# Graph layers and routed FFNs on one core: second-layer sums, both layer norms and the routing logits worked out node tile by node tile inside the last edge pass

## The chip, the core and the metric

The kernel runs on one core of one Trainium2 chip. The metric is the time of one execution in device microseconds (us). The core has TensorE (PE in the rows, PEld for its weight loads), VectorE (DVE), ScalarE (ACT), GpSimd (POOL) and SyncE (SP), each with its own instruction queue; SP and POOL are used here to issue DMAs, POOL the indirect ones. Engines wait for one another by semaphores.

## What is computed

A graph of 3125 nodes of 256 features, with 53125 typed edges sorted by target node (the code also copes with unsorted ones), goes through four blocks, each in the form x + block(layernorm(x)): an attention layer, a routed FFN with one expert per token, a relational graph layer pair, and a routed FFN with two experts per token. The change touches the end of the third block and the beginning of the fourth. From the reference:

```
def _rgcn_layer(x, W, b, src, dst, edge_type, num_nodes):
    xt = jnp.einsum('ni,rio->rno', x, W)
    msg = jax.nn.relu(xt[edge_type, src] + b)
    return jax.ops.segment_sum(msg, dst, num_segments=num_nodes)
h = _rgcn_layer(x, W0, b0, src, dst, edge_type, x.shape[0])
h = _rgcn_layer(h, W1, b1, src, dst, edge_type, x.shape[0])
...
logits = xt @ Wr + br                      # the fourth block, xt its input
top_p, top_idx = jax.lax.top_k(softmax(logits), 2)
mu = xt.mean(axis=-1, keepdims=True)
var = ((xt - mu) ** 2).mean(axis=-1, keepdims=True)
xn = (xt - mu) * jax.lax.rsqrt(var + LN_EPS)     # then an FFN per expert
```

After the second relational layer its sums are added to x (tensor X), x is normed (Y, the block's input, from which the 8 logits of each node come), and Y is normed again (Z, the FFN's input).

## The kernel before

Nodes are worked on in NT = 25 tiles of 128. Edges are worked on in tiles of 128, 16 tiles to a chunk (CK), and 26 chunks are run for sorted edges (SURE); 8 more stand behind a branch that is taken only for unsorted edges. The program is a row of stages. A stage is one block of instructions per engine; at its end the engines meet at a barrier and the stage's semaphores are cleared.

`edge_pass` runs twice. For each edge tile POOL gathers 128 rows of a table (`ep_ring<-rel_table,relI`, L1089) into a ring of 48 tiles; a slot is taken again once PE's products of the tile 48 before it are done. PE multiplies each tile with a 128x32 matrix of ones and zeros that DVE builds a chunk ahead (`ep_hot`, L1215), giving sums over a window of 32 nodes, four tiles to a PSUM bank (`ep_A`, L1184). ACT copies them (`ep_part`, L1136), PE turns them (`ep_B`, L1194), and DVE adds each window into the accumulator ACC, which holds features by nodes (L1247). The first run (layer 0) also works out, in the same chunks, the rows of the second layer's table from the node tiles whose sums are complete; a node tile counts as complete three chunks (LAG) after its number. The second run (layer 1) does nothing of that kind.

Then come three steps, one after another. `add_sums_stage` turns ACC back by PE (`as_ps`, L2014) and DVE adds it to X (L2021), 25 tiles. `router_stage(nc, g, 1)` starts with two calls of `layernorm`: 25 `bn_stats` (L345), a chain of seven small steps to the variance (L349 to L355), a square root on ACT, five small steps (L358 to L363), and 25 `tensor_scalar` (L367). While the second norm runs on DVE, PE turns the tiles of Y (`rt_t`, L1395), ACT copies them (L1416) and PE multiplies them with the gate weights (`rt_l`, L1401). DVE adds the gate's bias (L1446) and picks the two best experts from L1451 on; POOL then scatters the rows of Z to their experts' slots, after zero rows that SP wrote there at the start of the same stage (L1379, L1383). `experts_stage` and `combine_stage` follow.

## Time and profile before

| what | us |
|---|---|
| median of 3 runs | 3048.46 (3046.3 to 3048.89) |
| the profiled execution | 3047.59 |
| its span in the trace | 3045.8 |
| second edge pass, first to last gather issued | 1844.8 to 2363.5 |
| last sum of that pass starts | 2369.50 |
| sums added to X | 2375.13 to 2384.07 |
| two norms and the logits | 2385.46 to 2434.87 |
| choice of experts, then scatter | 2435.27 to 2516.9 |

The span is the profiled execution's own; some 1.8 us lie around it. Rows of the timeline give an instruction's start, its duration, its engine and line, what it writes and reads, and in brackets how long the engine was idle before it and what ended that; merged rows carry a count. A row of the view of stretches gives the busy time of PE, PEld, DVE, ACT and POOL (with counts), the granted clock of TensorE as a share, the DMA share and the GB/s.

### The profile page before, as it was taken

How to read it: one execution, taken by the hardware profiler on the slowest of the kernel's cores; microseconds unless marked ns; L12 is line 12 of the kernel's file. 1: busy time of each engine (PE TensorE's matmuls, PEld its weight loads, DVE VectorE, ACT ScalarE, POOL GpSimd, SP SyncE). 2: the span in 40 equal slices, each digit the busy share in tenths (PEclk: the TensorE clock that was granted, in tenths of full speed). 3: DMA queues.
4: the chain of work that ended last, by engine and by line, in shares of the span. 5: the costliest groups of instructions: out<-in, count | busy, mean ns of one | idle time of the engine just before them, and what ended most of it. 6: DMA issues, size and time to landing. Idle time of an engine off the chain costs nothing. (4 is left out here: it accounts for less than half of the span.)

```text
span 3045.8 us, 36918 instructions
## 1 busy us (share of the span) xinstructions
PE 1694.8 (56%) x9758; PEld 1179.7 (39%) x9758; DVE 1497.3 (49%) x4319; ACT 923.2 (30%) x2300; POOL 1399.1 (46%) x1479
## 2 busy tenths in 40 slices
PE   3466666662299509836565663333333506898970
PEld 2233333332288507713333331001100405888860
DVE  4466666658166585523333332222122615787863
ACT  1333333331055314411111111000000105777750
POOL 0577777720300220077777765777777050000016
PEclk9655555555599859958877775555555557999995
DMA  3344444421143114544555543333333415545544
GB/s 108 101 111 110 111 111 110 110 80 56 74 160 135 45 50 165 188 129 146 160 161 159 155 148 109 105 105 106 105 105 105 143 79 193 186 173 176 196 141 121
DMA packets 246374, 383.32 MB, mean 126 GB/s; under 512 B 48348, under 2 KB 188178, under 8 KB 245897
## 3 DMA queue, kind: packets, MB, share of 16 engines
q0 software_dynamic: 70704, 196.84, 22.1%
q1 hardware_dynamic: 175464, 184.22, 17.9%
q8 instruction: 71, 1.16, 0.2%
q14 instruction: 135, 1.11, 0.1%
HBM read 285.37 MB, written 96.18 MB: 125 GB/s over the span
## 5 line engine op out<-in xcount | busy, mean ns | idle before, releaser
L1089 POOL DMA_INDIRECT ep_ring<-rel_table,relI x832 | 789.5, 949 | 301.8 <-issue 298.8
L1247 DVE TENSOR_TENSOR ACC<-ACC,ep_B 128x64 f32 x832 | 184.8, 222 | 755.2 <-PE ep_B L1194 657.7
L712 POOL DMA_INDIRECT ga_ring<-h_table,srcI x416 | 406.7, 978 | 220.9 <-issue 220.9
L1184 PE MATMUL ep_A<-ep_ring,ep_hot 128*32 128x256 f32 x1664 | 199.2, 565 | 520.4 <-DMA ep_ring<-rel_table,relI 427.5
L1136 ACT ACTIVATE ep_part<-ep_A 128x256 f32<-128x256 f32 x208 | 79.7, 383 | 881.5 <-PE ep_A L1184 881.5
L1184 PEld LDWEIGHTS ep_A<-ep_ring,ep_hot 128*32 128x32 f32 x1664 | 41.0, 132 | 589.6 <-DMA ep_ring<-rel_table,relI 439.8
L1672 PE MATMUL ex_py<-ex_w_lo,ex_h_hi 128*128 128x256 f32 x720 | 213.5, 297 | 16.1 <-DVE ex_h_lo L1791 15.3
L1672 PE MATMUL ex_ph<-ex_x_lo,ex_w_hi 128*128 128x256 f32 (+1 forms) x592 | 188.3, 318 | 32.3 <-ACT ex_h_hi L1737 23.5
L1736 ACT ACTIVATE ex_hT<-ex_ph,ex_b1c 128x256 f32<-128x256 f32 (+1 forms) x296 | 154.3, 521 | 171.2 <-PE ex_ph L1674 170.4
L1673 PE MATMUL ex_py<-ex_w_hi,ex_h_lo 128*128 128x256 f32 x720 | 204.4, 284 | 0.0
L1674 PE MATMUL ex_py<-ex_w_hi,ex_h_hi 128*128 128x256 f32 x720 | 204.3, 284 | 0.0
L1791 DVE TENSOR_TENSOR ex_h_lo<-ex_hT,ex_h_hi 128x256 fp32r<-128x256 f32 (+1 forms) x296 | 142.3, 481 | 105.6 <-ACT ex_h_hi L1737 105.0
L1673 PE MATMUL ex_ph<-ex_x_hi,ex_w_lo 128*128 128x256 f32 (+1 forms) x592 | 184.3, 311 | 0.0
L1674 PE MATMUL ex_ph<-ex_x_hi,ex_w_hi 128*128 128x256 f32 (+1 forms) x592 | 183.5, 310 | 0.0
L1638 POOL DMA_DIRECT2D slots_out<-Y x19 | 13.8, 725 | 343.0 <-DVE Y L1802 329.7
L856 PE MATMUL ga_A<-ga_ring,ga_hot 128*32 128x264 f32 x832 | 115.3, 648 | 76.1 <-DVE ga_ring L945 73.0
L1194 PE MATMUL ep_B<-ident,ep_part 128*128 128x128 f32 x416 | 121.4, 388 | 58.7 <-ACT ep_part L1136 58.2
L1737 ACT ACTIVATE ex_h_hi<-ex_ph,ex_b1c 128x256 fp32r<-128x256 f32 (+1 forms) x296 | 153.9, 520 | 0.0
L1672 PEld LDWEIGHTS ex_py<-ex_w_lo,ex_h_hi 128*128 128x128 f32 x720 | 138.3, 192 | 29.7 <-DVE ex_h_lo L1791 27.9
L1673 PEld LDWEIGHTS ex_py<-ex_w_hi,ex_h_lo 128*128 128x128 f32 x720 | 138.6, 193 | 1.6
L1674 PEld LDWEIGHTS ex_py<-ex_w_hi,ex_h_hi 128*128 128x128 f32 x720 | 138.4, 192 | 0.0
L1638 POOL DMA_DIRECT2D slots_out<-Z x18 | 13.0, 723 | 271.5 <-DVE Z L1802 271.5
(348 smaller groups left out, 4113.2 us busy)
## 6 DMA issues: line engine op xcount, KB each, us to landing
Y<-in_L_ffn_W SPq DMA_DIRECT2D x30, 1024.0 KB
Z<-in_L_ffn_W SPq DMA_DIRECT2D x30, 1024.0 KB
rel_table<-rg_rows SPq DMA_DIRECT2D x25, 1024.0 KB
rel_table<-Z SPq DMA_DIRECT2D x25, 1024.0 KB
ep_ring<-rel_table,relI POOLq DMA_INDIRECT x832, 2.8
slots_in<-zrow SPq DMA_DIRECT2D x6, 2048.0 KB, 13.3
Y<-in_L_ffn_w SPq DMA_DIRECT2D x8, 1024.0 KB
Z<-in_L_ffn_w SPq DMA_DIRECT2D x8, 1024.0 KB
```

The source lines that it names most:

```text
L712: pool.indirect_dma_start(ring[:, k, :], None, g.Htab, bass.IndirectOffsetOnAxis(g.srcI[:, tile:tile + 1], axis=0)).then_inc(s_g[k // CK], 16)
L856: ins = nc.tensor.matmul(ps_A[k % 2][j * WIN:(j + 1) * WIN, 0:HROW], hot[:, s, t, :], ring[:, s * CK + t, :], start=True, stop=True)
L1089: pool.indirect_dma_start(ring[:, k, :], None, table, bass.IndirectOffsetOnAxis(g.relI[:, tile:tile + 1], axis=0)).then_inc(s_g[k // 4], 16)
L1184: ins = nc.tensor.matmul(ps_A[k % 2][j * WIN:(j + 1) * WIN, 0:D], hot[:, s, 4 * k + j, :], ring[:, s * CK + 4 * k + j, :], start=True, sto ...
L1194: ins = nc.tensor.transpose(ps_B[k % 2][:, j * P:(j + 1) * P], part[:, k % 2, j * P:(j + 1) * P], g.ident[:])
L1247: dve.tensor_tensor(acc, acc, b[:, :, j * WIN:(j + 1) * WIN], ALU.add).then_inc(s_acc, 1)
L1672: nc.tensor.matmul(out, left[0], right[1], start=first, stop=False)
L1673: nc.tensor.matmul(out, left[1], right[0], start=False, stop=False)
L1674: return nc.tensor.matmul(out, left[0], right[0], start=False, stop=last)
L1736: nc.scalar.activation(hT[:, c % 2, :], ps_h[c % 2][:, 0:B], func, bias=bias).then_inc(s_act, 1)
L1737: nc.scalar.activation(h_hi[:, c, :], ps_h[c % 2][:, 0:B], func, bias=bias).then_inc(s_hh, 1)
L1791: dve.tensor_tensor(h_lo[:, c, :], hT[:, c % 2, :], h_hi[:, c, :], ALU.subtract).then_inc(s_hl, 1)
```

## The change

A new function `last_edge_pass` takes the place of the second run of `edge_pass`, and what stood in `add_sums_stage` and in the first part of `router_stage(nc, g, 1)` is done in it. The node tiles are cut into six groups, ending at tiles 5, 10, 15, 20, 23 and 25. In chunk c PE first turns the sums of node tile c - 3 (`nodes`), and DVE adds them to X (`gain`) and takes their statistics (`stats`). When a group's last tile is there, DVE puts the group's two norms between the sums of the four quarters of this and the next chunk (`between`); PE turns its tiles of y in the next chunk (`turn`) and multiplies them with the gate weights in the one after (`logits`). What is left of the last two groups after the last chunk is in `last`. Before the pass SP copies X to DRAM (`x_saved`), on which DVE waits; then it loads the gate weights, on which PE waits, and writes the zero rows that the router stage wrote. A new `again_stage` does the whole work over for unsorted edges, from the saved X; for sorted ones each of four engines reads a flag and branches over it. `router_stage(nc, g, 1)` now begins with the choice of the experts. The first run of `edge_pass` only loses its switches.

```diff
+def last_edge_pass(nc, g):
+    CUTS = (0, 5, 10, 15, 20, 23, NT)
+    ends = lambda q: CUTS[q + 1] - 1 + LAG
+    def share(q, k):
+        return [t for t in range(CUTS[q], CUTS[q + 1]) if max(0, t - CUTS[q] - 1) == k]
...
+        def _(sp):
+            sp.dma_start(g.Xsave.rearrange("(t p) d -> p t d", p=P), g.X[:]).then_inc(s_save, 16)
+            sp.dma_start(gw[:], g.Wr.rearrange("(k p) e -> p k e", p=P)).then_inc(s_ld, 16)
+            sp.dma_start(gb[:], g.br.partition_broadcast(P)).then_inc(s_ld, 16)
+            rows = g.XB[0:trash, :].rearrange("(r p) d -> p r d", p=P)
...
+                sp.dma_start(rows[:, r:r + 16, :], bcast(g.zrow[:], 1, 16)).then_inc(s_out, 16)
...
+            sp.dma_start(rows, bcast(g.zrow[:], 1, (NB1 - NB1_MIN) * B1 // P)).then_inc(s_out, 16)
...
+        def _(act):
+            def root(q, k):
+                act.wait_ge(s_var, 2 * q + k + 1)
...
+            def copies(c, s, i, more, t, prev):
...
+                            for u in share(q, k):
+                                turned(u)
+                        if c == ends(q) and k == 1:
+                            root(q, 0)
+                        if (c, k) == ((ends(q), 3) if ends(q) == SURE - 1 else (ends(q) + 1, 0)):
+                            root(q, 1)
...
+            def nodes(t, added):
+                pe.wait_ge(s_acc, added + 8)
+                if t >= 2:
+                    pe.wait_ge(s_xa, t - 1)
+                for j in range(KD):
+                    ins = nc.tensor.transpose(ps_C[t % 2][:, j * P:(j + 1) * P], g.ACC[:, j, t * P:(t + 1) * P], g.ident[:])
...
+            def turn(t):
+                pe.wait_ge(s_ln, t + 1)
+                if t >= 1:
+                    pe.wait_ge(s_xT, t)
...
+            def products(c, s, i, more, t, prev):
+                if t is not None:
+                    nodes(t, c * CK)
...
+            def last():
+                for t in range(IN_PASS, NT):
+                    nodes(t, SURE * CK)
+                for t in range(CUTS[NG - 2], NT):
+                    turn(t)
+                for t in range(CUTS[NG - 2], NT):
+                    logits(t)
...
+            def gain(t):
+                dve.wait_ge(s_tc, t + 1)
+                dve.tensor_tensor(g.X[:, t, :], g.X[:, t, :], ps_C[t % 2][:, 0:D], ALU.add).then_inc(s_xa, 1)
...
+            def between(c, k):
+                if c >= LAG and k == 0:
+                    stats(c - LAG)
+                for q in range(NG - 1):
+                    if (c, k) == (ends(q), 1):
+                        dve.wait_ge(s_stat, CUTS[q + 1])
+                        variance(q)
+                    elif (c, k) == (ends(q), 2):
+                        first_norm(q)
+                    elif (c, k) == (ends(q), 3):
+                        more_stats(q)
+                        if c == SURE - 1:
+                            variance(q)
+                    elif (c, k) == (ends(q) + 1, 0):
+                        variance(q)
+                    elif (c, k) == (ends(q) + 1, 1):
+                        second_norm(q)
...
+                    if j == 3 and c < SURE:
+                        between(c, q)
+            def last():
+                q = NG - 1
+                for t in range(IN_PASS, NT):
+                    gain(t)
+                for t in range(IN_PASS, NT):
+                    stats(t)
+                dve.wait_ge(s_stat, NT)
+                variance(q)
+                second_norm(q - 1)
+                first_norm(q)
+                more_stats(q)
+                variance(q)
+                second_norm(q)
+                dve.wait_ge(s_lg, NT)
...
+            dve.wait_ge(s_save, 16)
+            table_chunks(dve, g, one_hots, sums, last, lambda: None)
...
+def again_stage(nc, g):
...
+            unsorted = dve.value_load(g.unsorted[0:1, 0:1], min_val=0, max_val=E)
+            with dve.If(unsorted > 0):
...
@@ build
-            stage(nc, g, edge_pass, 0)
-            stage(nc, g, edge_pass, 1)
-            stage(nc, g, add_sums_stage)
+            stage(nc, g, edge_pass)
+            stage(nc, g, last_edge_pass)
+            stage(nc, g, again_stage)
```

On VectorE, from the last window sum of the last pass to the next stages, before:

```order
L1247 TENSOR_TENSOR ACC<-ACC,ep_B 128x2x32
L634 UNCONDITIONAL_BRANCH
L2017 UNCONDITIONAL_BRANCH
L2021 TENSOR_TENSOR X<-X,as_ps 128x256 x25
L2003 UNCONDITIONAL_BRANCH
L1438 UNCONDITIONAL_BRANCH
L342 UNCONDITIONAL_BRANCH
```

The same place after the change (the five-step and seven-step chains are cut at the end of this piece):

```order
L1548 TENSOR_TENSOR ACC<-ACC,le_B 128x2x32
L1506 BN_STATS ln_st<-le_y 128x6 x3
L1477 TENSOR_TENSOR ln_mean<-ln_st 128x3
L1478 TENSOR_SCALAR ln_mean<-ln_mean 128x3
L1479 TENSOR_TENSOR ln_t<-ln_st 128x3
L1480 TENSOR_TENSOR ln_t<-ln_t 128x3
L1481 TENSOR_TENSOR ln_t<-ln_st 128x3
L1482 SCALAR_TENSOR_TENSOR ln_t<-ln_t 128x3
L1483 TENSOR_SCALAR ln_var<-ln_t 128x3
L1468 TENSOR_TENSOR X<-X,le_C 128x256 x2
L1472 BN_STATS ln_st<-X 128x6 x2
```

The 25 additions of the separate stage have become two behind the pass, and the statistics of three and of two tiles stand around them; the other 23 additions have moved up into the chunks.

On TensorE, from the last products of the pass to the next stages, before:

```order
L1184 MATMUL ep_A<-ep_ring,ep_hot 32x256 x4
L1194 MATMUL ep_B<-ident,ep_part 128x128 x2
L634 UNCONDITIONAL_BRANCH
L2008 UNCONDITIONAL_BRANCH
L2014 MATMUL as_ps<-ident,ACC 128x128 x50
L2003 UNCONDITIONAL_BRANCH
L1386 UNCONDITIONAL_BRANCH
L1395 MATMUL rt_t<-ident,Y 128x128 x8
L1401 MATMUL rt_l<-rt_gw,rt_xT 128x8 x2
```

And after:

```order
L1430 MATMUL le_A<-le_ring,le_hot 32x256 x4
L1444 MATMUL le_B<-ident,le_part 128x128 x2
L1404 MATMUL le_C<-ident,ACC 128x128 x4
L1412 MATMUL le_T<-ident,le_y 128x128 x10
L1418 MATMUL le_L<-le_gw,le_xT 128x8 x10
L1016 COMPARE_AND_BRANCH
```

Behind the last window two node tiles, five turned tiles and five tiles' logits are left on TensorE, instead of 25 of each.

On SyncE, the DMAs that it issues at the start of the last pass after the change, where it issued none before:

```order
L1337 UNCONDITIONAL_BRANCH
L1339 DMA x_saved<-X 128x25x256
L1340 DMA le_gw<-in_L_ffn_Wr 128x2x8
L1341 DMA le_gb<-in_L_ffn_br 128x8
L1346 DMA slots_in<-zrow 128x16x256 x4
L1349 DMA slots_out<-zrow 128x14x256
L1297 UNCONDITIONAL_BRANCH
```

The copy of X is new; the other six stood at the start of the router stage.

## Rows read from the trace of the kernel before

**Rows 1.** Busy times by stretch: the second edge pass, then the first (columns as told above).

```profile
1950.00:2050.00 100.00, 35.38 (x200) 9.98 (x200) 21.28 (x88) 7.66 (x20) 75.64 (x81) 0.50 0.36 105
1400.00:1500.00 100.00, 59.47 (x321) 35.36 (x321) 36.16 (x117) 19.02 (x40) 75.90 (x80) 0.83 0.51 157
```

**Rows 2.** The line of the gathers, second pass: min/median/max ns, idle before, landing.

```profile
L1089 POOL DMA_INDIRECT ep_ring<-rel_table,relI x416: 940/946/981, 1844.8 to 2363.5; - x139
...
  issue: 157.3, 416
...
DMA to landing us min/median/max: 2.7/2.7/3.7
```

**Rows 3.** The same line, first pass.

```profile
L1089 POOL DMA_INDIRECT ep_ring<-rel_table,relI x416: 942/946/1346, 1291.3 to 1813.0; - x139
...
DMA to landing us min/median/max: 2.7/2.8/6.4
```

**Rows 4.** Timeline: last products and last sums of the second pass.

```profile
2367.09 1.08 PE L1184 MATMUL ep_A<-ep_ring,ep_hot 128*32 128x256 f32 x8 [3.47 <-DMA ep_ring<-rel_table,relI]
...
2369.50 1.28 DVE L1247 TENSOR_TENSOR ACC<-ACC,ep_B 128x64 f32 x4 [4.46 <-PE ep_B L1194]
```

**Rows 5.** Timeline: from there to the first step that stays where it is.

```profile
2374.44 8.81 PE L2014 MATMUL as_ps<-ident,ACC 128*128 128x128 f32 x50 [5.07 <-PEq L101]
2375.13 8.94 DVE L2021 TENSOR_TENSOR X<-X,as_ps 128x256 f32<-128x256 f32 x25 [4.35 <-PE as_ps L2014]
...
2385.46 8.45 DVE L345 BATCH_NORM_STATS2 ln_st<-X  x25 [1.38 <-PEq L101]
...
2393.95 0.20 DVE L349 TENSOR_TENSOR ln_mean<-ln_st 128x25 f32<-128x25 f32 x1
...
2395.32 0.18 DVE L355 TENSOR_SCALAR ln_var<-ln_t 128x25 f32<-128x25 f32 x1
2395.59 0.23 ACT L1411 ACTIVATE ln_s<-ln_var 128x25 f32<-128x25 f32 x1 [26.97 <-DVEq L356]
2395.85 0.32 DVE L358 RECIPROCAL ln_r<-ln_s 128x25 f32<-128x25 f32 x1 [0.35 <-ACT ln_s L1411]
...
2396.86 0.19 DVE L363 TENSOR_TENSOR ln_r<-ln_r,ln_t 128x25 f32<-128x25 f32 x1
2397.41 8.16 DVE L367 TENSOR_SCALAR Y<-X,ln_mean,ln_r  x25 [0.37 <-DVE ln_r L363]
...
2423.89 0.67 PE L1395 MATMUL rt_t<-ident,Y 128*128 128x128 f32 x2
...
2424.35 3.42 PE L1401 MATMUL rt_l<-rt_gw,rt_xT 128*128 128x8 f32 x16
2424.59 0.38 ACT L1416 ACTIVATE rt_xT<-rt_t 128x256 f32<-128x256 f32 x1 [0.79 <-PE rt_t L1395]
...
2434.87 0.37 DVE L1446 TENSOR_TENSOR rt_L<-rt_l,rt_gb 128x200 f32<-128x200 f32 x1
2435.27 0.36 DVE L1451 TENSOR_REDUCE rt_mx<-rt_L 128x25 f32<-128x200 f32 x1
```

**Rows 6.** Timeline around the sort stage, which sorted edges branch over.

```profile
26.62 1.78 SPq L180 DMA_DIRECT2D X<-in_x  x1
31.62 0.39 SPq L409 DMA_DIRECT2D ft_w<-in_L_gnn_W  x1
```

**Rows 7.** Timeline, first pass: one of its longest gather issues and VectorE beside it.

```profile
1480.95 0.68 DVE L1215 TENSOR_TENSOR ep_hot<-dstrel,iota 128x512 f32<-128x512 f32 x1
...
1481.11 1.34 POOL L1089 DMA_INDIRECT ep_ring<-rel_table,relI  x1 [0.30 <-issue]
1481.55 0.29 DVE L1221 CAST ep_x_hi<-ACC 128x256 fp32r<-128x256 f32 x1
```

**Rows 8.** The DMA view of 2380 to 2420 us: GB/s a microsecond; zero rows, KB each, us to landing.

```profile
GB/s 0 0 0 0 0 8 62 328 366 346 357 352 347 346 347 314 351 350 347 347 348 311 356 346 346 349 347 314 354 345 366 325 343 349 350 354 170 16 0 0
...
slots_in<-zrow SPq DMA_DIRECT2D x4, 2048.0 KB, 15.2
```

More of the change, by code:

```diff
@@ new lines, in _ @@
+            unsorted = sp.value_load(g.unsorted[0:1, 0:1], min_val=0, max_val=E)
+            for k in range(KD):
+                sp.dma_start(raw[:, k * NREL:(k + 1) * NREL, :], g.rW1[:, k * P:(k + 1) * P, :].rearrange("r p o -> p r o")).then_inc(s_w, 16)
+            sp.dma_start(b2[:], bcast(g.rb1, 0, 2).partition_broadcast(P)).then_inc(s_w, 16)
+            for s in range(SLOTS):
+                sp.dma_start(g.scrap[s:s + 1, :], g.zrow[0:1, :]).then_inc(s_st[s], 16)
+            out = g.Gtabs[1][0:ZERO_ROW, :].rearrange("(r n) d -> n r d", n=NP)
@@ L1119, in _, with store @@
+            def store(t, s, u, n):
+                sp.wait_ge(s_relu, u * R2 + R2)
+                sp.dma_start(out[bass.ds(t * P, P), :, :], rows[:, s].rearrange("p a (b d) -> p (a b) d", b=2)).then_inc(s_st[s], 16)
+            with sp.Fori(0, NT // SLOTS) as i:
+                for s in range(SLOTS):
+                    store(i * SLOTS + s, s, i * SLOTS + s, None)
+            store(NT - 1, 0, NT - 1, None)
+            with sp.If(unsorted > 0):
+                anew(sp, store)
                 for s in range(SLOTS):
-                    sp.wait_ge(s_st[s], 16 * (stored[s] + 1))
+                    sp.wait_ge(s_st[s], 16 * (2 * stored[s] + 1))
@@ L1122, in _ @@
+            for s in range(SLOTS):
+                sp.wait_ge(s_st[s], 16 * (stored[s] + 1))
         @block.scalar
@@ L1158, in again @@
                 anew(act, tile)
-            chunks(act, lambda c, s: None, copies, last, again)
+            table_chunks(act, g, lambda c, s: None, copies, last, again)
         @block.tensor
@@ L1209, in _ @@
             pe.sem_inc(s_tp, 2)
-            chunks(pe, lambda c, s: None, products, last, again)
+            table_chunks(pe, g, lambda c, s: None, products, last, again)
         @block.vector
@@ L1343, in router_stage @@
     pre = f"rt{which}_"
-    gw_dram, gb_dram = (g.gate_w, g.gate_b) if which == 0 else (g.Wr, g.br)
     trash = NE * B0 if which == 0 else NB1 * B1
@@ L1349, in router_stage @@
         xT = sb("xT", [P, 4, KD, P])
-        L = sb("L", [P, NT, NE]); e1 = sb("e1", [P, NT, NE]); e2 = sb("e2", [P, NT, NE])
+        L = sb("L", [P, NT, NE]) if which == 0 else g.L
+        e1 = sb("e1", [P, NT, NE]); e2 = sb("e2", [P, NT, NE])
         oh = [sb("oh0", [P, NT, NE]), sb("oh1", [P, NT, NE])]
@@ L1373, in _ @@
         def _(sp):
[L1374 to L1384 removed]
+            if which == 0:
+                sp.dma_start(gw[:], g.gate_w.rearrange("(k p) e -> p k e", p=P)).then_inc(s_ld, 16)
+                sp.dma_start(gb[:], g.gate_b.partition_broadcast(P)).then_inc(s_ld, 16)
+                rows = g.XB[0:trash, :].rearrange("(r p) d -> p r d", p=P)
+                for r in range(0, trash // P, 16):
+                    sp.dma_start(rows[:, r:r + 16, :], bcast(g.zrow[:], 1, 16)).then_inc(s_z, 16)
@@ L1429, in _ @@
             pool.wait_ge(s_slot, 1)
-            pool.wait_ge(s_z, 16 * (-(-(trash // P) // 16)))
+            if which == 0:
+                pool.wait_ge(s_z, 16 * (-(-(trash // P) // 16)))
             n = 0
```

393 lines of the change are left out of this document (289 added, 104 removed).

## The prediction

> **What bounds the kernel now.** I read four views, in this order. The busy times of two stretches come first, because the change moves work from one stretch into another: in the second edge pass VectorE is busy 21.28 of 100 us, TensorE 35.38, ScalarE 7.66 and GpSimd 75.64 [rows 1]. That GpSimd figure looks like slack and isn't. The line of the gathers shows that all 416 issues follow one another with nothing but issue time between them, and not one waited for a product [rows 2]: first start 1844.8, last 2363.5, so (2363.5 - 1844.8) / 415 = 1.25 us each. The pass is bound by POOL's issuing, and everything else in it waits for gathers. What is put into the others' idle time there is free as long as it doesn't slow POOL and doesn't come behind the last gather.
>
> The timeline behind the pass is the opposite case. From the end of the last sum, 2369.50 + 1.28 = 2370.8 [rows 4], to the start of the expert choice at 2435.27, 64.5 us go by [rows 5] in which POOL has nothing to do and the work stands in one row: branch and barrier 3.6, additions 8.9, barrier 1.4, statistics, chain, norm, statistics, chain, norm, bias. All of it is needed before the choice, and the choice is needed before the scatter. So this stretch is on the path in full, and what leaves it is gained in full. That is the size of the prize: 64.5 less what stays behind the last sum.
>
> **What stays behind the last sum.** I put VectorE's remaining row together from prices in [rows 5]. Each run of n tiles costs n times the spacing of the long rows plus some 0.08 for the last one's end: statistics 8.45 / 25 = 0.34, addition 8.94 / 25 = 0.36, norm 8.16 / 25 = 0.33. The chain to the variance runs from 2393.95 to 2395.50: 1.55. The five steps behind the root run from 2395.85 to 2397.05: 1.2. The root with its two hand-overs is 2395.85 - 2395.50 = 0.35. These are for 25 columns; groups of three or two columns will be a little shorter, which I leave as a margin. In the order of the code: statistics of 3 tiles 1.1, chain 1.55, two additions 0.8, two statistics 0.75, chain 1.55, five steps and 3 norms 2.3, five steps and 2 norms 1.95, statistics 0.75, chain 1.55, root 0.35, five steps and 2 norms 1.95. Sum 14.6.
>
> TensorE can be later than that. Its turns of tiles 20 to 22 (0.67 each, then a copy of 0.38 on ScalarE, since there is one bank) are done by about 5. Tile 23 is normed at about 9.5, so the turns of 23 and 24 with the copy between them end at about 11.5. The logits of five tiles stand behind both: 16 instructions take 3.42, a tile is four of them, so 0.86 a tile and 4.3 in all: 15.8. VectorE waits for that, and its bias step of 0.37 then ends at **16.3**. VectorE alone would give 15.0.
>
> **The stages behind it.** The move from the pass into the next stage was 2374.44 - 2370.8 = 3.65 [rows 4, 5], and its form stays. Then comes a stage with only a read flag and a branch. The trace has one such, the sort stage: from the end of SP's last DMA of the stage ahead, 28.40, to the first one behind it, 31.62, there are 3.2 us for two borders [rows 6]. One plain border is 1.4 [rows 5], which leaves 1.8. From above, I take the pass's own jump: 3.65 against 1.4 is 2.25 more, so 1.8 + 2.25 = 4.05. Nothing tells which of the two the new stage's bodies resemble; I take 2.85, between them. Together 6.5, with 5.5 and 7.7 as ends. The choice of experts then starts 16.3 + 6.5 = 22.8 after the last sum, not 64.5: **41.7 gained**.
>
> **What moves into the pass, and what hides it.** VectorE gets 23 additions (8.3), 43 statistics ahead of the last sum (14.6), 43 norms (14.0), nine chains (14.0) and nine runs of five steps (10.8): 61.7, less for the short columns, so about 60 us in 519. It is idle 78.7 of 100 us there [rows 1]. A group of four tiles comes every 5.0 us and takes it 1.28; the largest piece put between two groups is a root's wait, five steps and five norms, 3.3, against 3.7 idle. TensorE gets 0.67 + 0.67 + 0.86 for each tile, about 50 us in all, against 64.6 idle of 100. Turning a node tile at a chunk's start makes the chunk's first products wait for the sums of the chunk before. That is late by a microsecond or two, and the 48 slots of the ring, 60 us of issues, cover it. In the last chunk only three norms with their steps, 2.6, stand ahead of the last sums, within the idle 3.7; the last sum comes no later for them. Cost of both: nothing. If the cover were gone, each microsecond by which the last sum slips would be lost in full.
>
> SP now copies X (3200 KB) first and VectorE waits for it, TensorE for the gate weights behind it. Zero rows of 2048 KB land 15.2 after their issue with others queued ahead [rows 8], so 3200 KB should take up to 15.2 * 3200 / 2048 = 24 us, and at the 350 GB/s of the same view 9.4. The first products then start some 5 to 20 us later than before. POOL needs its first slot back only at 1844.8 + 60 = 1905, and what has piled up is worked off at about 3 us a group against 5. Cost nothing, from 0 to 24 if I am wrong about the ring. The zero rows follow, 9984 KB; before, they ran beside the norms, and nothing waited for them. In the first pass landings grew from 2.7 to 6.4 at most under 157 GB/s [rows 1, 3] and POOL went on. Zero again.
>
> **What POOL pays.** This is the one term that I can't read off. With VectorE busy 36.16 of 100 in the first pass, 14.9 more than in the second, the 416 gathers took 1813.0 - 1291.3 = 521.7 against 518.7: 3.0 more for about 78 us of added VectorE work, 3.8% of it [rows 1 to 3]. On 60 us this is 2.3. The upper end comes from the longest issue: 1.34 against 0.95, beside a CAST and a 128x512 operation [rows 3, 7]. If each of the 48 issues that 60 us of work can meet lost 0.4, it would be 19. Below nothing it can't go, since no issue was under 0.94. I take 2.5, because the first pass is the same loop with the same mix of small and mid-sized operations.
>
> Here the trace stands against a rule. Four tenths are lost by an issue beside a VectorE CAST in [rows 7]. The Trainium skill, "SBUF — State Buffer", section "Who interferes with whom", says that copy, cast and tensor_scalar can enter a mode in which they hold the port pair that they share with GpSimd for their whole length, and whichever comes second is blocked. By that rule, the 43 norms, which are tensor_scalar, would each cost their full length on POOL.
>
> **Sum.** 3047.59 for the profiled execution, of which 3045.8 is span; - 41.7 + 2.5 = **3008**. The median of before, 3048.46, is 0.9 above the profiled one, so both may sit a microsecond higher. Experts and combine stay as they are, only earlier.
>
> **Rivals.**
> 1. POOL is held up by the norms alone, for their whole length: 43 * 0.33 = 14 us. Time 3047.6 - 41.7 + 14 = 3020. For it speaks that the loss in [rows 7] falls on a CAST from SBUF to SBUF, which a norm resembles more than a window sum does. Against it: the first pass has 25 such CASTs and 25 subtractions and loses only 3.0 in all.
> 2. Slower: every microsecond of VectorE work added to the pass costs POOL one, as the pass has no other slack. 60 lost against 41.7 gained: 3066. It turns into a loss from 42 / 60, seven tenths. Against it are the 3.8% of the first pass; for it only that the added pieces there are shorter than the new bursts of 3.3, which cover two whole issues or more.
> 3. No change: the copy of X and the zero rows, 13184 KB, hold up POOL's start. At the 350 GB/s of [rows 8] they last 39. If POOL could issue nothing in that time, 39 of 41.7 would be gone: 3045. Against it: POOL's median issue is 946 ns in the first pass with 157 GB/s under way, and 946 in the second with 105 [rows 1 to 3].
> 4. The change doesn't do what it says: VectorE or TensorE fall behind in the last chunks and the tail holds a whole group more. A group more is one variance chain, five steps, five norms and their turns, some 8 us: 3016. The group of three at tile 23 is small, and its pieces fit.
>
> **How the numbers follow.** Forecast 3008 (3001 to 3014): 0.76, with rival 4's small forms in it. Rival 1 and anything between it and the upper bound of POOL's term (3014 to 3025): 0.14. Rival 4 in full: 0.03. Rival 3: 0.03. Rival 2: 0.04. The range's lower end takes short transitions (- 1.0), no loss on POOL (- 2.5), and short columns (- 2); its upper end takes 19 on POOL in place of 2.5 (3047.6 - 41.7 + 19). That gives 3001 to 3025. A difference under 0.2%, 6 us, is what a measurement of this kernel can't tell from none. Faster by more: 0.76 + 0.14 + 0.03 = 0.93. Within: 0.03. Slower: 0.04.
>
> **What would show it.** Gathers of the last pass: first to last start 521 (right), 533 (rival 1), 579 (rival 2), with issues of 1.0 to 1.35 in the bursts. From the last sum to the bias step's end: 16.3, TensorE's last logits just ahead of it. From there to the choice of experts: 6.5. First products after the copy of X, 5 to 20 late, and no POOL wait for products. If POOL is seen waiting for TensorE in the pass, the cover that I named is gone and the text is wrong at its root.

## The result, and the profile after

| | kernel before | changed kernel |
|---|---|---|
| median, us | 3047.39 (3046.3 to 3048.89, 4 runs) | 3019.19 (3017.26 to 3020.11, 4 runs) |
| profiled execution, us | 3047.59 | 3018.6 |
| its span | 3045.8 | 3016.6 |

The ratio is 0.9904, 95% interval 0.9889 to 0.9919. The change gains 28.2 us by the medians, 29.0 between the profiled executions. The forecast was 39, so 10 us of the expected gain are missing. Cut at the places that the prediction named, the two traces differ like this (the last column is what it adds to the time):

| stretch | before | after | predicted | measured |
|---|---|---|---|---|
| start to the last pass's first gather | 1844.8 | 1847.2 | 0 | +2.4 |
| first to last gather of that pass | 518.7 | 519.0 | +2.5 | +0.3 |
| last gather to the end of the last sum | 7.3 | 7.3 | 0 | 0 |
| end of the last sum to the choice of experts | 64.5 | 26.7 | -41.7 | -37.8 |
| choice of experts to the combine's first gather | 528.3 | 534.0 | 0 | +5.7 |
| from there to the end, and around the span | 84.1 | 84.5 | 0 | +0.4 |

The sum of the last column is -29.0.

**In the pass.** The view of stretches, the same 100 us as in [rows 1] (PE, PEld, DVE, ACT, POOL busy, clock, DMA share, GB/s):

```profile
1950.00:2050.00 100.00, 44.82 (x237) 16.59 (x238) 34.03 (x134) 9.77 (x28) 75.63 (x81) 0.50 0.37 105
```

The line of the gathers, against [rows 2]:

```profile
L1330 POOL DMA_INDIRECT le_ring<-rel_table,relI x416: 940/946/1227, 1847.2 to 2366.2; - x139
...
  issue: 156.4, 416
...
DMA to landing us min/median/max: 2.7/2.8/3.5
```

VectorE has 12.75 us more busy time in these 100 us. From 1850 to 2360 it has 53.8 more (160.11 against 106.32) and TensorE 41.4 more. The 416 issues take 519.0 us from first to last in place of 518.7, and not one waits for a product. The pass is bound by POOL as before, and POOL doesn't notice the new work.

**The start of the pass.** The timeline there, and one row of the DMA view of 1845 to 1900 us (KB, us to landing):

```profile
1845.90 0.37 SPq L1339 DMA_DIRECT2D x_saved<-X  x1
...
1860.39 1.31 DVE L1464 TENSOR_TENSOR le_hot<-dstrel,iota 128x512 f32<-128x512 f32 x2 [21.02 <-issue]
...
1861.13 1.08 PE L1430 MATMUL le_A<-le_ring,le_hot 128*32 128x256 f32 x8 [22.49 <-DVE le_hot L1464]
```

```profile
x_saved<-X SPq DMA_DIRECT2D x1, 3200.0 KB, 13.1
```

The copy of X lands 13.1 us after its issue, at 1859.0, and the first products run at 1861.13, where the kernel before had them at 1851.45. The ring takes that.

**Behind the pass.** The timeline that answers to [rows 4, 5]:

```profile
2372.19 1.28 DVE L1548 TENSOR_TENSOR ACC<-ACC,le_B 128x64 f32 x4 [2.19 <-PE le_B L1444]
...
2384.21 4.28 PE L1418 MATMUL le_L<-le_gw,le_xT 128*128 128x8 f32 x20
...
2386.28 0.73 DVE L1512 TENSOR_SCALAR Z<-le_y,ln_mean,ln_r 128x256 f32<-128x256 f32 x2
...
2388.59 0.37 DVE L1567 TENSOR_TENSOR gate_logits<-le_L,le_gb 128x200 f32<-128x200 f32 x1 [1.58 <-PE le_L L1418]
...
2400.14 0.36 DVE L1820 TENSOR_REDUCE rt_mx<-gate_logits 128x25 f32<-128x200 f32 x1 [11.18 <-PEq L101]
```

From the last sum's end, 2373.47, to the bias step's end, 2388.96, there are 15.5 us, and TensorE's logits end just ahead of it. Then VectorE stands idle for 11.18. The records of the engines' queues (DVEq is VectorE's, PEldq one of TensorE's; count, min/median/max ns, first and last start) show who is late. First the end of the pass, then the branch of the new stage on TensorE, then the end of that stage:

```profile
L1297 DVEq DRAIN  x1: 51/51/51, 2391.8 to 2391.8; - x1
...
L1297 DVEq EVENT_SEMAPHORE  x1: 21/21/21, 2392.1 to 2392.1; - x1
```

```profile
L1619 PEldq COMPARE_BRANCH  x1: 3926/3926/3926, 2395.4 to 2395.4; - x1
```

```profile
L1581 SPq DRAIN  x1: 7/7/7, 2395.5 to 2395.5; - x1
L1581 ACTq DRAIN  x1: 81/81/81, 2395.5 to 2395.5; - x1
L1581 DVEq DRAIN  x1: 70/70/70, 2396.7 to 2396.7; - x1
L1581 PEldq DRAIN  x1: 61/61/61, 2399.3 to 2399.3; - x1
```

The pass is over at 2392.1, 3.1 after the bias step. The new stage for unsorted edges then lasts until 2399.6: three engines are through their branch by 2396.7, and TensorE, whose branch alone takes 3.93 us, is through at 2399.3.

**In the experts.** The choice starts 35.1 us earlier than before, and the experts' first DMA too (2523.42 to 2488.30). The combine's first gather is only 29.4 earlier. The loss is in two places. The last experts' 24 blocks run in a loop of three turns of eight, and POOL stores a result every 13.65 us, except over the loop's two edges. Timeline of the first edge, before (stores at 2654.97 and 2675.49, a gap of 20.5):

```profile
2653.03 0.28 PE L1674 MATMUL ex_py<-ex_w_hi,ex_h_hi 128*128 128x256 f32 x1
...
2653.15 0.28 PE L1672 MATMUL ex_ph<-ex_x_lo,ex_w_hi 128*128 128x256 f32 x1
...
2653.83 1.28 ACT L1731 ACT_TABLE_LOAD   x1 [2.25 <-issue]
...
2660.17 0.58 PE L1672 MATMUL ex_ph<-ex_x_lo,ex_w_hi 128*128 128x256 f32 x1 [5.42 <-ACT ex_h_hi L1737]
```

And after (stores at 2619.87 and 2643.44, a gap of 23.6):

```profile
2617.94 0.28 PE L2043 MATMUL ex_py<-ex_w_hi,ex_h_hi 128*128 128x256 f32 x1
...
2623.84 0.58 PE L2041 MATMUL ex_ph<-ex_x_lo,ex_w_hi 128*128 128x256 f32 x1 [5.63 <-issue]
...
2625.02 0.69 DVE L2158 TENSOR_TENSOR ex_w_lo<-Y,ex_w_hi 128x512 fp32r<-128x512 f32 x1 [5.90 <-issue]
...
2625.68 1.28 ACT L2105 ACT_TABLE_LOAD   x1 [5.27 <-PE ex_ph L2043]
```

Before, TensorE goes over the edge without a gap, works on for 1.6 us, and only then waits for ScalarE, which is late over the edge. After, TensorE itself stands for 5.63 "on issue" (idle, with nothing in the profile that it waits for), and ScalarE and TensorE take their turns behind that. The clock adds to it. The view of stretches, before and then after, same columns as above:

```profile
2656.00:2660.00 4.00, 0.00 (x0) 0.00 (x0) 0.13 (x1) 2.00 (x3) 0.00 (x0) 0.68 0.98 361
2660.00:2664.00 4.00, 3.83 (x18) 3.83 (x19) 3.02 (x6) 2.72 (x7) 0.00 (x0) 0.50 0.03 9
2664.00:2668.00 4.00, 4.00 (x34) 4.00 (x34) 2.05 (x5) 2.75 (x7) 0.00 (x0) 0.97 0.00 0
```

```profile
2621.00:2625.00 4.00, 1.16 (x5) 1.17 (x6) 0.00 (x0) 0.00 (x0) 0.00 (x0) 0.66 0.99 355
2625.00:2629.00 4.00, 2.90 (x14) 2.61 (x13) 1.54 (x3) 3.31 (x7) 0.00 (x0) 0.50 0.06 23
2629.00:2633.00 4.00, 4.00 (x23) 4.00 (x23) 1.72 (x3) 1.48 (x5) 0.00 (x0) 0.56 0.00 0
```

After its pause TensorE gets 0.50 of its clock (1.2 of 2.4 GHz) until about 2664 before and 2632 after, and in 4 us it gives 23 matmuls at 0.56 where it gives 34 at 0.97. Before, the low clock covers one stretch of 4 us after the pause; after, nearly two. Both edges together cost 20.5 + 20.5 - 2 x 13.65 = 13.7 before, and 23.6 + 23.7 - 27.3 = 20.0 after: 6.3 more, which covers the 5.7 of the table.

The trace also records the DMA packets that bring instruction code, in queues of their own: q8 has packets of 16 KB, q14 of 8 KB. The rows (packets, MB, share of the engines) for 2655 to 2675 us before, and then for 2620 to 2643 us after:

```profile
q14 instruction: 4, 0.03, 0.5%
```

```profile
q8 instruction: 3, 0.05, 0.9%
q14 instruction: 4, 0.03, 0.4%
```

Before, q8 brings nothing while an edge is crossed, at the second edge neither. After, it brings three packets at each edge, the first of them between 2620 and 2622, ahead of TensorE's start at 2623.84.

So there are two gaps to explain: 4.7 at the border and 5.7 in a part of the program that the change doesn't touch. My theory: both are jumps, at which an engine has to fetch its code anew, and the second hangs on where the code lies (theory A). The rivals are named in each expectation. Run 1 stands for experiment 1, and so on.

### The profile page after: what moved, and what is told of

It is laid out like the page before. It is cut to its first block and busy times, and to the rows that moved or that the text cites. A ratio compares the mean times of both kernels' runs of the same rounds, so it can differ in the third digit from the quotient of the medians.

```text
span 3016.6 us, 36862 instructions
## 1 busy us (share of the span) xinstructions
PE 1716.8 (57%) x9758; PEld 1186.2 (39%) x9758; DVE 1518.4 (50%) x4439; ACT 925.0 (31%) x2310; POOL 1401.2 (46%) x1479
## 5 line engine op out<-in xcount | busy, mean ns | idle before, releaser
L1330 POOL DMA_INDIRECT le_ring<-rel_table,relI x416 | 393.5, 946 | 156.4 <-issue 156.4
L1081 POOL DMA_INDIRECT ep_ring<-rel_table,relI x416 | 398.1, 957 | 144.8 <-issue 141.5
L1238 DVE TENSOR_TENSOR ACC<-ACC,ep_B 128x64 f32 x416 | 92.3, 222 | 343.8 <-PE ep_B L1185 290.0
L1548 DVE TENSOR_TENSOR ACC<-ACC,le_B 128x64 f32 x416 | 92.3, 222 | 333.9 <-PE le_B L1444 282.5
L1430 PE MATMUL le_A<-le_ring,le_hot 128*32 128x256 f32 x832 | 112.3, 633 | 231.9 <-DMA le_ring<-rel_table,relI 192.4
L1175 PE MATMUL ep_A<-ep_ring,ep_hot 128*32 128x256 f32 x832 | 88.6, 507 | 219.1 <-DMA ep_ring<-rel_table,relI 195.0
L1374 ACT ACTIVATE le_part<-le_A 128x256 f32<-128x256 f32 x104 | 39.8, 382 | 433.7 <-PE le_A L1430 433.7
L1127 ACT ACTIVATE ep_part<-ep_A 128x256 f32<-128x256 f32 x104 | 39.9, 384 | 402.7 <-PE ep_A L1175 402.7
## 6 DMA issues: line engine op xcount, KB each, us to landing
slots_in<-zrow SPq DMA_DIRECT2D x6, 2048.0 KB, 10.7
```

Source lines behind the costliest of these rows:

```text
L1081: pool.indirect_dma_start(ring[:, k, :], None, table, bass.IndirectOffsetOnAxis(g.relI[:, tile:tile + 1], axis=0)).then_inc(s_g[k // 4], 16)
L1238: dve.tensor_tensor(acc, acc, b[:, :, j * WIN:(j + 1) * WIN], ALU.add).then_inc(s_acc, 1)
L1330: pool.indirect_dma_start(ring[:, k, :], None, table, bass.IndirectOffsetOnAxis(g.relI[:, tile:tile + 1], axis=0)).then_inc(s_g[k // 4], 16)
L1430: ins = nc.tensor.matmul(ps_A[k % 2][j * WIN:(j + 1) * WIN, 0:D], hot[:, s, 4 * k + j, :], ring[:, s * CK + 4 * k + j, :], start=True, sto ...
```

## The experiments

**1 and 2. The experts' loop written out**, in the changed kernel and in the one before:

```diff
-            turn = 3 if which == 0 else 4
+            turn = 3 if which == 0 else 12
```

> The changed kernel with the last experts' 24 blocks written out (12 turns of two blocks in place of 4 in a loop of three), so that no engine goes back over a loop's edge there. In the changed kernel the results' stores stood 13.65 us apart, and 23.6 and 23.7 at the two edges: 10.0 us each. Theory A (what the change lost in the experts is lost at these edges, by the engines' fetching of code): both edges go, so about 3019.2 - 20 = 2999 us, stores 13.65 apart throughout, and the stretch from the choice of experts to the combine's first gather is then as long as in the kernel before unrolled in the same way. Rival B (the experts lose 5.6 us for another reason, a lower clock or memory traffic, that only shows at the edges): the 20 us shrink by much less, and the gap to the kernel before unrolled stays at 28 us.

> The kernel before with the same unrolling of the last experts' 24 blocks. Its stores stood 20.5 us apart at the two edges, 6.9 over the pace each. Theory A: about 3047.4 - 13.8 = 3033.6 us, and from the choice of experts to the combine's first gather as long as in the changed kernel unrolled, to 0.5 us; the change is then worth 34 to 35 us between the two unrolled kernels, in place of 28. Rival B: the stretch stays 5 us shorter than in the changed kernel unrolled, and the change stays worth 28.

Measured: 2995.66 us (ratio to before 0.9833, 0.9816 to 0.9849) and 3031.80 (0.9949, 0.9932 to 0.9966). All stores stand 13.3 to 14.0 us apart in both, 13.65 in the median, and TensorE, VectorE and ScalarE wait on issue for no longer than 0.6 us between the blocks. The stretch from the choice to the combine is 512.0 in the changed kernel and 513.6 in the other, against 534.0 and 528.3 with the loop. That is some 1.5 apart where I had allowed 0.5, but with the sign turned: the changed kernel's loss in the experts is gone with the edges. (Its 23.5 us of gain are more than the edges' 20.0. The border in this trace is 9.2 in place of 11.2, with the same code ahead of it, and from the choice to the first store it takes 122.0 in place of 124.2. The kernel before gains 15.6 where its edges cost 13.7.) Rival B falls. Between the two kernels written out, the change is worth 36.1 us, and the forecast was 39.

**3. Without the stage for unsorted edges:**

```diff
-            stage(nc, g, again_stage)
```

> The changed kernel without the stage that follows the last pass. It leaves out the path that works the nodes out anew when edges were not sorted, which these inputs never take; the time is that of the kernel without its branch, its jump and its barrier. Theory (TensorE's jump over the untaken body, 4.1 us until its drain at 2399.3, sets this border, 11.2 us from the last step of the pass to the choice of experts): about 5.5 us less at the border, 5.6 us between the two. Rival (the 11.2 us are the jump at the end of the pass and the router's own start, and the stage lies beside them): under 2 us less. For the experts' edges: theory A says that what an edge costs depends on where the code lies, so with the code moved down it may be anything between 5 and 12 us each; if it is 10.0 again, placement of the experts' code is not what makes 6.9 into 10.0.

Measured: 3012.61 us (0.9888, 0.9872 to 0.9905), 6.6 less than the changed kernel. The border, on the timeline:

```profile
2387.36 0.37 DVE L1567 TENSOR_TENSOR gate_logits<-le_L,le_gb 128x200 f32<-128x200 f32 x1 [1.57 <-PE le_L L1418]
2393.38 0.36 DVE L1820 TENSOR_REDUCE rt_mx<-gate_logits 128x25 f32<-128x200 f32 x1 [5.66 <-PEq L101]
```

11.18 became 5.66: the stage costs 5.5, as the theory had it. The experts' edges changed too: gaps of 22.5 and 21.6, and q8 brings no packet in either, as in the kernel before. Its waits between 2550 and 2860 us (total, times, longest), and then the changed kernel's:

```profile
DVE ex_w_lo L2158 <- issue: 12.8, 6, 6.1
...
ACT L2100 <- issue: 11.3, 2, 5.7
```

```profile
DVE ex_w_lo L2158 <- issue: 14.0, 9, 6.1
...
PE ex_ph L2041 <- issue: 11.3, 2, 5.6
...
ACT L2100 <- issue: 4.1, 2, 2.2
```

Not one instruction of the experts differs between the two. With the code moved, TensorE's two waits are gone, and ScalarE's two have grown from 2.2 to 5.7.

**4. The stage twice:**

```diff
+            g.ag = "ag2_"
+            stage(nc, g, again_stage)
```

> The changed kernel with the stage that follows the last pass written twice, neither body taken. Theory: the border from the pass's last step to the choice of experts grows by one such stage, 5 to 6 us (2392.1 to 2399.6 is 7.5 with its barrier, of which TensorE's jump 4 to 5). Rival (its branch lies beside the router's start): under 2 us. The experts' edges again show what moved code does to them: 10.0 us each if placement plays no part, else another value; the total moves by both together.

Measured: 3023.98 us (0.9923, 0.9907 to 0.9940), 4.8 more than the changed kernel.

```profile
2406.34 0.36 DVE L1821 TENSOR_REDUCE rt_mx<-gate_logits 128x25 f32<-128x200 f32 x1 [15.83 <-PEq L101]
```

The second stage adds 4.6 at the border, a little under the 5 to 6 expected. The edges: TensorE 5.3 each, gaps of 21.2 and 23.4.

**5. Without the copy of X:**

```diff
-            sp.dma_start(g.Xsave.rearrange("(t p) d -> p t d", p=P), g.X[:]).then_inc(s_save, 16)
...
-            sp.wait_ge(s_save, 16)
...
-            dve.wait_ge(s_save, 16)
```

> The changed kernel without the copy of X to memory and the two waits on it. It leaves out the saved copy that the path for unsorted edges would need. Theory (that copy delays the first products by some 10 us and costs nothing, since the gathers start on their own and the ring takes 64 tiles of them): within 1 us of the changed kernel's 3019, the gathers of the last pass still 519 us from first to last, the first products near 1851 in place of 1861. Rival (the copy's transfer delays the first gathers or the zero rows): 2 to 5 us less. The experts' edges stay at 10.0 us each if no code on their engines moves, or move if an instruction more or less does it.

Measured: 3016.99 us (3011.7 to 3020.64; ratio 0.9899, 0.9882 to 0.9916), not told apart from the changed kernel. The gathers take 519.2. The first products come at 1858.63, only 2.5 us earlier, where I had expected 1851:

```profile
1853.74 1.29 DVE L1462 TENSOR_TENSOR le_hot<-dstrel,iota 128x512 f32<-128x512 f32 x2 [13.77 <-issue]
...
1858.63 1.08 PE L1428 MATMUL le_A<-le_ring,le_hot 128*32 128x256 f32 x8 [19.39 <-DMA le_ring<-rel_table,relI]
```

VectorE builds its first matrices 6.7 us earlier than in the changed kernel, and TensorE then waits another 4.9 us for the first gathers. No cost of the copy shows. (The ring has 48 slots, not the 64 of the expectation.) The border is 9.0 in this trace. The experts' gaps are 21.1 and 23.6, where the changed kernel has 23.6 and 23.7, although no instruction on TensorE or ScalarE was added or taken away; TensorE's waits are still there (10.7 in two).

**6. The norms done twice:**

```diff
+                    nc.vector.tensor_scalar(more_y[:, n % 4, :], src, g.ln_mean[:, t:t + 1], g.ln_r[:, t:t + 1], ALU.subtract, ALU.mult).then_inc(s_more, 1)
```

> The changed kernel with each of the 46 norms of the first 23 node tiles done twice, the second time into a scratch tile that nobody reads: 46 x 0.33 = 15 us more of VectorE's work of the very kind that the prediction's first rival named, 43 of them while the gathers are issued. Theory (such work doesn't hold GpSimd): the gathers still 519 us from first to last, to 1 us, and only the 3 norms behind the pass show: about +1 us in all. Rival (they hold GpSimd while they run): the gathers 530 to 535 us from first to last, and the kernel 12 to 16 us slower than the changed one.

Measured: 3019.21 us (0.9905, 0.9889 to 0.9922), the changed kernel's own time. The time alone would prove little, since the border in this trace is 9.3 in place of 11.2. The line of its gathers:

```profile
L1331 POOL DMA_INDIRECT le_ring<-rel_table,relI x416: 942/946/1452, 1850.5 to 2371.6; - x139
```

521.1 from first to last, 2.1 more than in the changed kernel, for 43 more norms, or 14 us, beside the gathers. I had allowed 1, and every other kernel here lies at 518.7 to 519.7, so a little is lost. The longest issue rose to 1.45, so some are delayed, but the median stays at 946. The rival wanted 530 to 535 and is out: about a seventh of the norms' time is paid.

**7. 32 semaphore increments more on TensorE**, in the second choice of experts:

```diff
+            if which == 1:
+                for _ in range(32):
+                    pe.sem_inc(s_xT, 1)
```

> The changed kernel with 32 semaphore increments more on TensorE alone, in the second choice of experts, where TensorE has nothing to do for 10 us. They do nothing but move TensorE's code behind them, that of the last experts' loop among it. Theory A (what an engine loses at a loop's edge depends on where its own code lies): TensorE's 5.6 us at each edge change, to 0 (as before) or to another value, while VectorE's 6.1 and ScalarE's 2 stay; if TensorE's go to 0, the kernel is 4 to 7 us faster. Rival (the 5.6 us are how the three engines stand to each other at the edge, not a place): all stays at 10 us over the pace at each edge, and the kernel's time within 1 us.

Measured: 3017.85 us (0.9900, 0.9884 to 0.9917). TensorE's 5.6 at each edge stayed, and it has 1.6 more at a later line. The gaps are 23.85 and 23.76. This run doesn't tell the two apart: either the place plays no part in the 5.6, or 32 instructions don't reach the next place that would do. That 32 instructions bring a wait at another line speaks for the place.

**8. The body for unsorted edges in the pass's own branch.** The bodies of TensorE, ScalarE, VectorE and SP become a function each, and stand where the pass has a branch already:

```diff
-            table_chunks(pe, g, lambda c, s: None, products, last, lambda: None)
+            table_chunks(pe, g, lambda c, s: None, products, last, anew)
...
-            stage(nc, g, again_stage)
```

> The changed kernel with the body for unsorted edges moved from its stage into the branch that the last pass has already for their chunks, and that stage gone. All is computed. Theory (the border's cost is a jump and a barrier, not the length of what is jumped over): the border falls by 5 to 6 us, as without the stage at all (idle 5.7 us of VectorE in place of 11.2), about 3013 us. Rival (a longer body costs more to jump over): the idle time stays above 8 us. The experts' edges again by where the code comes to lie.

Measured: 3014.72 us (0.9887, 0.9870 to 0.9904).

```profile
2395.39 0.36 DVE L1793 TENSOR_REDUCE rt_mx<-gate_logits 128x25 f32<-128x200 f32 x1 [5.41 <-DVEq L101]
```

The border is 5.41, about as without the stage. The edges are 9.9 each over the pace. The kernel gains 4.5 by the medians where the border gives 5.8; from the choice to the combine it takes 535.9, some 2 us more than the changed kernel.

**9. 154 increments more on TensorE in the kernel before**, at the start of the second choice of experts:

```diff
+            if which == 1:
+                for _ in range(154):
+                    pe.sem_inc(s_pad, 1)
```

> The kernel before with 154 semaphore increments more on TensorE at the start of the second choice of experts, where TensorE waits for 57 us for the first norm. 154 is by how many of its compute and branch instructions the changed kernel has TensorE's loop of the last experts further along. Theory A (the stall of an engine at a loop's edge hangs on where its code lies): TensorE, which crosses both edges in the kernel before without a gap, now stands still 5 to 6 us at each, the stores' gap there goes from 20.5 to about 23.6 us, and the kernel is about 6 us slower than before. Rival (the length of the code ahead plays no part): the two edges stay at 20.5 and the time within 1 us of before's.

Measured: 3062.90 us (1.0047, 1.0031 to 1.0062), 14.9 more than the kernel before, not 6. Two things are in that. The first is my own error: the wait of 57 us that I gave as cover belongs to the first choice of experts, and in the second TensorE waits only 14.7 for the norm. Its first transposes wait for nothing but the increments:

```profile
2410.65 1.94 PE L1399 MATMUL rt_t<-ident,Y 128*128 128x128 f32 x8 [25.45 <-issue]
```

They stood at 2397.97 before, and the pass ended 1.6 later here, so some 11 us come from there. The second is what the run was made for. The waits of the experts, this kernel's and then those of the kernel before:

```profile
DVE ex_w_lo L1793 <- issue: 12.1, 5, 6.0
...
PE ex_ph L1676 <- issue: 10.2, 2, 5.4
...
ACT L1735 <- issue: 4.5, 2, 2.3
```

```profile
DVE ex_w_lo L1789 <- issue: 11.7, 4, 5.7
...
ACT L1736 <- issue: 4.6, 2, 2.4
...
ACT L1731 <- issue: 4.4, 2, 2.3
```

TensorE now has two waits on issue, the longest 5.4, where it had none, and VectorE's are as they were; ScalarE has two where it had four. The q8 packets are there too, three in each gap, where the kernel before has none. From the choice to the combine it is 532.0 in place of 528.3. The gaps are 23.9 and 20.9: TensorE's pause shows in full at the first edge and is mostly covered at the second.

**10. 358 increments inside TensorE's untaken body** of the changed kernel:

```diff
             with pe.If(unsorted > 0):
+                for _ in range(358):
+                    pe.sem_inc(s_pad, 1)
```

> The changed kernel with 358 semaphore increments more inside TensorE's body for unsorted edges, which isn't taken: nothing of them runs, TensorE has more to jump over, and its code behind lies that much further. For the border, theory (a jump costs by itself, not by the length of what it passes): the border's idle time of VectorE stays at 9 to 11 us. Rival (by the length): TensorE's body grows from 180 to 540 instructions, so its 4 us become 10 or more. For the experts' edges, theory A: TensorE's 5.6 us at each edge may go to 0 or stay, by where the code comes to lie; only that they change, here or in the kernel before with its increments, shows the place to matter.

Measured: 3018.50 us (0.9902, 0.9887 to 0.9917).

```profile
2400.26 0.36 DVE L1823 TENSOR_REDUCE rt_mx<-gate_logits 128x25 f32<-128x200 f32 x1 [11.02 <-PEq L101]
```

TensorE passes 358 instructions more for 11.0 at the border, where it was 11.2. TensorE's branch itself takes 3.54 us, against 3.93 in the changed kernel. A jump is paid for as a jump, not by its length. At the edges TensorE has 12.4 in two, the gaps are 23.5 and 24.3.

**11. Merged and written out together**, experiments 1 and 8 in one:

> The changed kernel with both costs taken out that the runs so far put a number to: the body for unsorted edges in the last pass's own branch (4.5 to 5.5 us) and the last experts' 24 blocks written out (23.5 us). All is computed. Theory (the two add up, since they lie one behind the other in the chain): 3019.2 - 5 - 23.5 = about 2990.5 us, ratio to the kernel before 0.981. Rival (what the border gives is lost again later, by where code comes to lie): 2995 to 2997.

Measured: 2994.41 us (2991.36 to 2995.93; ratio 0.9820, 0.9807 to 0.9834). It beats both kernels, by 54 and by 25 us, but experiment 1 alone gives 2995.66, and the two can't be told apart. The border gave 3.9 (idle 5.3 in place of 9.2); in the profiled execution the last pass begins 3.1 later and the stretch to the combine is 1.8 longer (513.8), both against run 1. The time lies 0.6 under the rival's 2995 to 2997 and 3.9 over the theory's 2990.5. But most of what the border gave is used up ahead of it, by the later start of the pass, and not behind it as the rival has it. Run 12 shows the start to differ by 2.7 between two executions of one program, so the run doesn't tell whether the two gains add up.

**12. The changed kernel again:**

> The changed kernel itself once more, to see how much of the small differences between the traces is the place of the code and how much differs between executions of one program. If they belong to the program: the stores' gaps at the experts' edges again 23.6 and 23.7 us to 0.3, TensorE again 5.6 us at each, VectorE's wait at the border again 11.2, the gathers from 1847.2 to 2366.2 to 0.5, and the time 3019 to 1 us. Rival (chance between executions): the gaps anywhere between 20.5 and 23.9, as over the kernels so far, the border 9 to 11.2, the start of the last pass 1845 to 1850.

Measured: 3019.59 us (0.9898, 0.9881 to 0.9914). VectorE's wait at the border is 11.1 again, and TensorE's waits at the edges are 11.5 in two, the longest 6.1; the gaps are 24.4 and 23.8. That both engines' waits are there belongs to the program. Their size holds less well: the first gap is 0.8 longer than in the first trace, where I had allowed 0.3. The start of the last pass differs more: 1849.9 here, 1847.2 in the first trace.

## Why the prediction was right and where it was wrong

The direction and the mechanism of the gain held, and the size was 10 us too large. The measured 3019.2 lies within 3001 to 3025, but not within 3001 to 3014, for which the prediction had put 0.76. The part above 3014 was there for a cost on POOL of up to 19, and that cost didn't come. What filled it were two costs that the prediction had too small or at nothing, and a later start of the pass. That the time lies within the wide bounds is in this respect luck. By its own steps:

**"What leaves it is gained in full": it was.** The 64.5 us behind the last sum became 26.7, and everything up to the experts moved with them.

**The row behind the last sum, 16.3: measured 15.5.** The short columns that I left as a margin are the difference (a chain of 3 columns takes 1.36 us, not 1.55), and the bias step does wait for TensorE's logits, by 1.58.

**"What POOL pays", +2.5: measured +0.3.** The step scaled the first pass's 3.0 by VectorE's busy time, so most of that 3.0 has another cause, which no run isolates. Run 6 doubles the norms and pays 2.1. POOL's median issue in the last pass is 946 or 947 ns in every one of these kernels. Rival 1 gave 3020, which is nearly the time measured, and it is wrong all the same: no hold-up by the norms is in the trace. A time that fits doesn't prove its mechanism.

The Trainium skill's rule ("SBUF — State Buffer", section "Who interferes with whom"), by which tensor_scalar can hold the port pair shared with GpSimd, would give up to 14 us in the pass and up to 14 more in run 6. These traces show 0.3 and 2.1, so the norms here don't hold GpSimd's issues for their length. GpSimd does nothing but issue DMAs in this pass. Whether that is the reason, or whether these norms don't enter that mode, no run shows.

**"Together 6.5" for the borders: measured 11.2. This step failed.** The new stage alone costs 5.5 by run 3 and 4.6 by run 4, in place of 2.85. TensorE's branch over the body takes 3.93 us of that by itself. I had priced it from the sort stage, where SP alone was seen, and put an end on it with VectorE's jump (4.05). The engine that decides is TensorE, at 2399.3, 2.6 behind VectorE, and no row that I used was one of TensorE's own jumps. What remains without the stage is 5.7 or 5.4 (runs 3 and 8), where I had 3.65. The border isn't the same in all kernels that have the stage: it is 11.0 to 11.2 in the changed kernel and runs 7, 10 and 12, but 9.0 to 9.3 in runs 1, 5 and 6. In the first four, VectorE is 2.1 us late at the step between pass and stage, where the semaphores are cleared (2394.2 against the barrier's 2392.1), and TensorE has to wait for it before its branch; in the other three VectorE isn't late there. Run 3 has this 2.1 too, so its 5.5 compares like with like. What makes VectorE late stays open.

**"Experts and combine stay as they are, only earlier": wrong by 5.7 us.** No instruction of them changed, but their code moved. Each engine goes back over the loop's edge twice and waits there, on issue, 5 to 6 us or less or not at all. Run 1 and run 2 show that the loss is in the edges, to within the 2 us or so by which the time from the choice to the first store differs between kernels. Run 3 takes TensorE's wait away and lengthens ScalarE's, by removing a stage far ahead of the loop. Run 9 gives TensorE the wait in the kernel before, by adding instructions on TensorE alone, and VectorE's stays. Run 12 shows that it is no accident of one execution. And the trace shows code being fetched: each of the nine traces in which TensorE waits at the edges (the changed kernel and runs 4 to 10 and 12) has three q8 packets between the two stores at each edge, and the two in which it doesn't (the kernel before and run 3) have none. That q8 serves TensorE is read from this coincidence; in the kernels written out it brings packets too, ahead of need, as nothing there waits. So TensorE's wait at the edge is a wait for code, and it hangs on TensorE's own code ahead of the loop. Not every wait goes by the engine's own place alone: ScalarE's four became two in run 9, without an edit to its code. What else moves the gaps (21.1 in run 5, with TensorE's waits in place) stays open. Which places are the bad ones stays open: of the shifts tried on TensorE only that of run 3, which brings its loop back to nearly the place of before, took the wait away, and runs 4, 7, 8 and 10 kept it.

The Trainium skill has the rule for this ("Runtime: NRT & Kernel Launch", section "Instruction fetch mechanics"): code is fetched ahead in sequence, in blocks, and a taken branch whose target isn't among the two pages that the engine holds has to wait for a transfer. The waits and the q8 packets that come and go together with the place in runs 3 and 9, the border that doesn't grow with the body in run 10, and the 23.5 us of run 1 agree with it. How the pages lie in this program no run here shows.

**The start of the pass, +2.4,** stays open in part. The changed kernel itself begins that pass at 1847.2 or 1849.9 in two executions, so most of it can be chance. But the kernel before and its two variants lie at 1841.4 to 1846.2 and the changed one with its variants at 1845.8 to 1850.5, so some 2 us may be the program's. They arise before any instruction that the change adds: the first pass's first gather is at 1291.3 before and 1292.7 after, and that pass's gathers take 521.7 before and 523.6 after (521.0 to 522.8 in the traces of the kernel before and its variants, 522.3 to 524.3 in the others), though its instructions are the same.

**The copy of X and the work in the chunks: cost nothing, as said.** Of the 13 us for which VectorE waits on it, run 5 gives back 2.5 at the first products and nothing at the end.

## What to carry to other kernels

Work moved into the idle time of a pass that GpSimd's gathers bind is nearly free, and what it leaves behind on a serial stretch is gained in full. Price each new stage by the slowest engine's jump, TensorE's above all: the stage cost 4.6 and 5.5 us here though its body isn't taken. A rare body can stand in a branch that is there already (5.8 us less at the border here). Before writing "the rest stays as it is", look at the loops behind the edit: each edge cost 7 to 11 us here, depending on the code ahead of it, and writing the loop out gained 15.6 us in the kernel before and 23.5 in the changed one, where the whole change gained 28.2.

## What the runs showed of the hardware that was not expected

- A loop's edge can cost an engine up to 7 us of waiting on issue (the longest waits: TensorE 5.3 to 6.7, VectorE 5.7 to 7.0, ScalarE 2.0 to 5.7), and TensorE then runs at 0.50 of its clock for some 4 to 9 us more. 154 more instructions on TensorE alone, far ahead of the loop, brought it a wait of 5.4 where it had none (run 9).
- The fetching of code can be seen in the trace: 16 KB packets in queue q8, three at each edge where TensorE waits and none where it doesn't.
- TensorE's branch over a body that isn't taken takes 3.93 us, and passing over 358 more instructions costs nothing (3.54 for the branch, 11.0 against 11.2 at the border). A semaphore increment on TensorE costs some 0.16 us (154 in 25.45 us, a border among them; the 32 of run 7 start within 4.8 us).
- 43 `tensor_scalar` of 128x256 at 0.33 us each, put beside GpSimd's 416 indirect DMA issues, made these 2.1 us longer.
